# Three input transposes of a graph network moved from TensorE to crossbar DMAs, with a new order of work

## What was changed

The normalised input z is split in SBUF into `h_split` (high: ScalarE's relu, low: VectorE's remainder), and SyncE transposes both parts with one DMA into `hT`; likewise `h2_split` into `h2T` and `att_split` into `attT`. The six float32 transposes per graph on TensorE are gone. The two all-reduces of the weight preparation are replaced by a TensorE transpose, VectorE operations on its result, and a matmul with ones; half of the W1 products move to GpSimd. PSUM banks are dealt out anew, and the order and lags of every engine's list are new.

```diff
+            def norm1_transpose(g):
+                done(sp, s["hT_set"], g)
+                free(sp, s["xl_done"], g)
+                sp.dma_start_transpose(hT[:, g.two].rearrange("p s (k n) -> p (s k) n", n=N),
+                                       h_split[:, g.two].rearrange("p s c -> p (s c)")).then_inc(hT_here[g.two], 16)
+            def norm2_transpose(g):    # as above: h2_split -> h2T, free: qk_done, v_done
+            def att_transpose(g):      # as above: att_split -> attT, free: wo_done
...
             # SyncE
-                (e3_transpose_first, 10), (e3_transpose_last, 10), (load_adj, 2), (load_x, 0), (store, 11),
+                (e3_transpose_last, 9), (att_transpose, 10), (store, 11), (norm1_transpose, 3), (e3_transpose_first, 8),
+                (load_adj, 1), (load_x, 0), (norm2_transpose, 6),
...
             # GpSimd
-                pool.wait_ge(s["largest_set"], 2)
-                pool.partition_all_reduce(largest_all[:, 0:2], largest[:, 0:2], 128, bass.bass_isa.ReduceOp.max).then_inc(s["largest_all_set"], 1)
...
             # ScalarE
             def relu1(g):
-                done(act, s["t1_done"], g)
-                free(act, s["xl_done"], g)
-                act.activation(hT[:, g.two, 0, :], T1[:, 0:D], ACT.Relu).then_inc(s["hT_high"], 1)
+                done(act, s["z_set"], g)
+                wait(act, hT_here[g.two], g.dma2 - 16)
+                act.activation(h_split[:, g.two, 0, :], z[:, g.two, 0, :], ACT.Relu).then_inc(s["hT_high"], 1)
...
             # VectorE
             def relu1_low(g):
                 done(dve, s["hT_high"], g)
-                free(dve, s["xl_done"], g)
-                remainder(hT[:, g.two, 1, :], T1[:, 0:D], hT[:, g.two, 0, :], "hT_set")
+                wait(dve, hT_here[g.two], g.dma2 - 16)
+                remainder(h_split[:, g.two, 1, :], z[:, g.two, 0, :], h_split[:, g.two, 0, :], "hT_set")
...
-                (relu1_low, 5), (v_low, 10), (xl2_evac, 8), (norm1_apply, 4), (gat2_scores, 8), (norm1_moments, 2),
-                (gat2_recip, 8), (qk_low, 9), (variance1, 2), (gat1_scores, 6), (elu, 7), (residual1, 8), (mha_max, 9),
-                (norm2_moments, 8), (ab_high, 5), (variance2, 8), (gat1_recip, 6), (att_low, 11), (ab_low, 5), (xl_evac, 5),
-                (norm2_apply, 8), (ab2_evac, 7), (att_norm, 10), (residual2, 11), (relu2_low, 8),
+                (xl2_evac, 6), (relu2_low, 7), (ab_high, 4), (v_low, 9), (ab_low, 4), (xl_evac, 4), (gat2_scores, 6),
+                (mha_max, 8), (att_low, 10), (relu1_low, 3), (residual2, 11), (norm1_moments, 2), (gat1_scores, 4), (elu, 5),
+                (gat2_recip, 6), (variance1, 2), (residual1, 6), (norm2_moments, 6), (variance2, 6), (qk_low, 7),
+                (ab2_evac, 5), (norm2_apply, 6), (gat1_recip, 4), (att_norm, 9), (norm1_apply, 2),
...
             # TensorE
+            def spread_largest(n, first, last, count):
+                pe.wait_ge(s["ident_set"], 5)
+                pe.wait_ge(s["ones_set"], 4)
+                pe.wait_ge(s["largest_set"], count)
+                rows = last - first
+                pe.transpose(S[0:rows, n, 0:128], largest[:, first:last], ident[:, :]).then_inc(s["largest_turned"], 1)
+                pe.wait_ge(s["largest_diag_set"], n + 1)
+                pe.matmul(S[:, n, 128:128 + rows], ones[0:rows, :], largest_diag[0:rows, first:last], start=True, stop=True).then_inc(s["largest_spread"], 1)
+                pe.wait_ge(s["power_set"], 2 * n + 1)
...
-            def norm1_transpose(g):
...
-                for k in range(KD):
-                    ins = pe.transpose(T1[:, k * N:(k + 1) * N], z[:, g.two, 0, k * 128:(k + 1) * 128], ident[:, :])
-                ins.then_inc(s["t1_done"], 1)
...
-                (scores1_mask, 6), (transpose_ab, 6), (transpose1, 7), (scores2, 8), (qk, 9), (scores1, 6), (aggregate1, 7),
-                (transpose2, 8), (scores3_mask, 9), (scores3_first, 9), (aggregate2, 8), (scores3_last, 9), (project1, 5),
-                (att_transpose, 11), (project2, 7), (mha_av, 10), (project_out, 11), (norm1_transpose, 4),
-                (norm2_transpose, 8), (project_v, 9),
-            ], graphs))
+                (scores3_mask, 8), (scores3_first, 8), (scores2, 6), (scores3_last, 8), (transpose_ab, 4), (transpose1, 5),
+                (scores1_mask, 4), (scores1, 4), (project_out, 11), (aggregate1, 5), (transpose2, 6), (project_v, 8), (qk, 7),
+                (aggregate2, 6), (project2, 5), (mha_av, 9), (project1, 3),
+            ], graphs), before={0: lambda: spread_largest(0, 0, 2, 2), 4: lambda: spread_largest(1, 2, 6, 3)})
```

More of the change, by code:

```diff
@@ L174, in gnn_kernel @@
         bank = ctx.enter_context(nc.psum_tensor("bank", [128, 8, 512], F32))
[L175 to L190, removed]
+        XL = bank[:, 0:2, :]
+        ABT = bank[:, 2, 0:N // 2].bitcast(F16)
+        Z = bank[:, 3]
+        ET = bank[:, 6]
+        O1 = bank[:, 1]
+        X2 = bank[:, 6]
+        Z2 = bank[:, 7]
+        ET2 = bank[:, 6]
+        O2 = bank[:, 2]
+        QK = bank[:, 7]
+        V = bank[:, 3]
+        S = bank[:, 4:6, :]
+        AV = bank[:, 2]
         WO = bank[:, 0]
-        names = """ident_set ones_set pick_set w1_in w2_in proj_in w1_prod w1_set w2_prod w2_set largest_set largest_all_set power_set scale_set q_power_set w_scaled
+        names = """ident_set ones_set pick_set w1_in w2_in proj_in w1_prod w1_set w2_prod w2_set largest_set largest_turned row_largest_set largest_diag_set largest_spread power_set scale_set q_power_set w_scaled
             w1_high w1_low split_high split_low b1_plus_one w2_summed shift2_set
@@ L205, in gnn_kernel @@
         e3T_here = [sem(f"e3T_here{i}") for i in range(4)]
+        hT_here = [sem(f"hT_here{i}") for i in range(2)]
+        h2T_here = [sem(f"h2T_here{i}") for i in range(2)]
+        attT_here = [sem(f"attT_here{i}") for i in range(2)]
         stored = [sem(f"stored{i}") for i in range(4)]
@@ L234, in load_x @@
             def load_x(g):
[L235 removed]
+                if g.n < 3:
                     return
@@ L240, in load_adj @@
             def load_adj(g):
+                if g.n == 0:
+                    return
                 free(sp, s["masks_set"], g, 4)
@@ L252, in e3_transpose @@
                                        e3_split[:, g.two, half].rearrange("p s h n -> p (s h n)")).then_inc(e3T_here[2 * half + g.two], 16)
+            def norm1_transpose(g):
[4 more added lines that the diff above has]
+            def norm2_transpose(g):
+                done(sp, s["h2T_set"], g)
+                free(sp, s["qk_done"], g)
+                free(sp, s["v_done"], g)
+                sp.dma_start_transpose(h2T[:, g.two].rearrange("p s (k n) -> p (s k) n", n=N),
+                                       h2_split[:, g.two].rearrange("p s c -> p (s c)")).then_inc(h2T_here[g.two], 16)
+            def att_transpose(g):
+                done(sp, s["attT_set"], g)
+                free(sp, s["wo_done"], g)
+                sp.dma_start_transpose(attT[:, g.two].rearrange("p s (k n) -> p (s k) n", n=N),
+                                       att_split[:, g.two].rearrange("p s c -> p (s c)")).then_inc(attT_here[g.two], 16)
             def e3_transpose_first(g):
@@ L258, in e3_transpose_last @@
                 e3_transpose(g, 1, "e3_low_last")
-            sp.dma_start(x_in[:, 0, :], x[0]).then_inc(x_here[0], 16)
+            for n in range(2):
+                sp.dma_start(x_in[:, n, :], x[n]).then_inc(x_here[n], 16)
             for k in range(KD):
@@ L295, in _, with picks @@
             pool.memset(ab_split[:, :, :], 0.0).then_inc(s["ab_zero"], 1)
[L296 to L302, removed]
+            def picks():
+                pool.memset(pick[:, :, :, :], 0.0).then_inc(s["pick_set"], 1)
+                for n in range(4):
+                    side, row = pick[:, n % 2].rearrange("p (a c) m -> p a c m", a=2), 2 * H * (n // 2) + 2 * (n % 2)
+                    pool.wait_ge(s["pick_set"], n + 1)
+                    pool.affine_select(out=side, in_=side, compare_op=ALU.not_equal, fill=1.0, base=-row,
+                                       pattern=[[-H, 2], [-1, 2], [0, 128]], channel_multiplier=1).then_inc(s["pick_set"], 1)
             def products_w1():
-                pool.wait_ge(s["largest_set"], 2)
-                pool.partition_all_reduce(largest_all[:, 0:2], largest[:, 0:2], 128, bass.bass_isa.ReduceOp.max).then_inc(s["largest_all_set"], 1)
+                pool.wait_ge(s["w1_in"], 16 * 5)
+                for k in range(KD):
+                    pool.tensor_tensor(prod[:, 2 * k + 1, :].rearrange("p (a c) -> p a c", a=2), w1[:, k, :, 0:HF // 2],
+                                       att1[:, 1, :].rearrange("p (a c) -> p a c", a=2), ALU.mult).then_inc(s["w1_prod"], 1)
             def products_w2():
@@ L375, in _ @@
             steps(lambda graphs: run([
-                (e3_last_halves, 10), (rsqrt1, 3), (masks, 4), (rsqrt2, 8), (normalise, 6), (diagonal2, 7),
```

(144 more changed lines are left out.)

40 lines of the change are left out of this document (19 added, 21 removed).

## The computation

```python
h = jnp.maximum(_layernorm(x, axis=-1), 0.0)
x = x + _L0_gnn_ref(adj, h, ...)   # two graph attention layers: 4 heads of 128 with elu, then 1 head of 256
h = jnp.maximum(_layernorm(x, axis=-1), 0.0)
x = x + _L1_gnn_ref(h, adj, ...)   # masked attention, 8 heads of 32; relu(out) @ Wo
# one graph attention layer:
xl = (x @ W).reshape(B, N, H, F)
e = leaky_relu(asrc[:, :, None, :] + adst[:, None, :, :], 0.2)
attn = softmax(where(mask, e, -1e9), axis=1)
out = einsum('bsdh,bshf->bdhf', attn, xl) + bias
```

## The kernel as it stood

| | before |
|---|---|
| median of three runs | 830.63 us (830.33 to 832.25) |
| the profiled execution | 830.55 us, span 828.7 us |
| TensorE busy | 757.9 us (91%) |
| VectorE busy | 666.2 us (80%) |
| ScalarE busy | 595.5 us (72%) |
| GpSimd busy | 504.4 us (61%) |
| DMA traffic | 59.55 MB, mean 72 GB/s |

### Profiler output for the unedited kernel

The page is one execution under the profiler, slowest core; times in us unless marked ns, Lnnn a source line. Parts: engine busy times, 40 slices in busy tenths (PEclk is TensorE's granted clock), DMA queues, the critical chain, the costliest instruction groups (busy, mean ns, idle before and its releaser), DMA issues.

```text
span 828.7 us, 27132 instructions
## 1 busy us (share of the span) xinstructions
PE 757.9 (91%) x8776; PEld 625.0 (75%) x8776; DVE 666.2 (80%) x2015; ACT 595.5 (72%) x1865; POOL 504.4 (61%) x733
## 2 busy tenths in 40 slices
PE   0128999999999999999999999999999999999983
PEld 0117788888888888888888888888888888888762
DVE  1635888888888888888888888888888898888863
ACT  0035877877787787877878777787777877787852
POOL 3245566766676666766667666676666766676441
PEclk9959999999999999999999999999999999999997
DMA  7000244324333333433343335333343333332242
GB/s 209 9 13 11 43 78 79 76 65 78 85 79 69 72 78 85 78 69 72 78 84 77 69 73 78 84 76 66 73 84 81 71 72 73 78 68 54 52 78 58
DMA packets 165976, 59.55 MB, mean 72 GB/s; under 512 B 138448, under 2 KB 165456, under 8 KB 165840
## 3 DMA queue, kind: packets, MB, share of 16 engines
q1 hardware_dynamic: 165840, 57.83, 34.4%
HBM read 15.86 MB, written 8.39 MB: 29 GB/s over the span
## 4 chain that ended last, share of the span: by engine, by line
POOL 45%; issue 41%; PE 6%; DVE 4%; DMA 1%; POOLq 1%; SPq 1%; ACT 1%; DVEq 0%; ACTq 0%
POOL e_split L343 9%; POOL e_split L341 8%; POOL eTn L333 7%; POOL rstd L355 5%; POOL mask_mha L371 5%; POOL absent L370 4%; POOL mask_gat L373 3%; POOL diag L326 3%; PE bank L769 2%; POOLq L55 1%; DMA x_in<-in_x_dram 1%; PE bank L974 1%; DVE z L597 1%; DVE top L721 1%; POOL prod L312 1%
## 5 line engine op out<-in xcount | busy, mean ns | idle before, releaser
L355 POOL TENSOR_TENSOR rstd<-var,minus_half 128x1 f32<-128x1 f32 x128 | 71.7, 560 | 239.9 <-DVE var L591 232.8
L467 ACT ACTIVATE e<-bank,nmx,q_power 128x128 f32<-128x128 f32 x512 | 185.7, 477 | 5.6 <-DVE nmx L726 5.6
L343 POOL TENSOR_TENSOR e_split<-e,e_split 128x512 f16<-128x512 f32 x128 | 153.1, 1196 | 10.3
L793 PE MATMUL bank<-w,h1T 128*128 128x258 f32 x512 | 122.3, 381 | 0.7 <-DVE shift L564 0.7
L769 PE MATMUL bank<-w_split,hT 128*128 128x260 f16 x768 | 99.5, 280 | 14.6 <-DVE hT L569 14.6
L417 ACT ACTIVATE eT<-lr,nmx 128x128 f32<-128x128 f32 x256 | 99.0, 396 | 4.4 <-DVE nmx L678 4.4
L793 PEld LDWEIGHTS bank<-w,h1T 128*128 128x128 f32 x512 | 92.2, 190 | 11.9 <-DVE shift L564 1.1
L769 PE MATMUL bank<-h2T,proj_split 128*128 128x128 f16 x1536 | 96.8, 220 | 0.2
L769 PEld LDWEIGHTS bank<-w_split,hT 128*128 128x128 f16 x768 | 71.4, 99 | 31.6 <-issue 15.0
L769 PEld LDWEIGHTS bank<-h2T,proj_split 128*128 128x128 f16 x1536 | 89.0, 98 | 1.5 <-DVE h2T L569 0.5
L486 ACT ACTIVATE attT<-bank 128x256 f16<-128x256 f32 x64 | 24.6, 385 | 88.4 <-PE bank L875 88.3
(11 more groups left out here) (118 smaller groups left out, 1991.1 us busy)
## 6 DMA issues: line engine op xcount, KB each, us to landing
x_in<-in_x_dram SPq DMA_DIRECT2D x64, 128.0 KB, 2.1
out_dram<-x_out SPq DMA_DIRECT2D x64, 128.0 KB, 1.7
adj_in<-in_adj_dram SPq DMA_DIRECT2D x64, 64.0 KB, 2.3
e3T<-e_split SPq DMA_TRANSPOSE x128, 3.1
w<-in_L_gnn_W_dram SPq DMA_DIRECT2D x2, 256.0 KB, 3.2
w<-in_L_gnn_W_dram SPq DMA_DIRECT2D x1, 512.0 KB, 6.7
att<-in_L_gnn_att_src_dram SPq DMA_DIRECT2D x1, 256.0 KB, 4.6
att<-in_L_gnn_att_dst_dram SPq DMA_DIRECT2D x1, 256.0 KB, 5.9
```

What stands on the lines that cost most here:

```text
L343: pool.tensor_tensor(e3_split[:, g.two, half, 1], e, e3_split[:, g.two, half, 0], ALU.subtract).then_inc(s[low_set], 1)
L355: pool.tensor_tensor(rstd[:, g.two, which:which + 1], var[:, g.two, which:which + 1], minus_half[:, :], ALU.pow).then_inc(s[rstd_set], 1)
L467: ins = act.activation(e3[:, g.two, h, :], S[:, h // 4, (h % 4) * N:(h % 4 + 1) * N], ACT.Exp, bias=nmx3[:, g.two, h:h + 1], scale=q_power ...
L793: ins = pe.matmul(X2[:, 0:D + 2], h1T[:, g.two, k * F:(k + 1) * F], w2[:, k, :], start=k == 0, stop=k == H - 1)
```

## A guess before measuring

TensorE was taken to bound the kernel. About 60 periods x 0.93 us = 56 us, plus 13 us at the start, gave 831 - 69 = 762 us; with half the VectorE loss avoided 756, stated as 757 us, range 735 to 785.

## On the chip

New time over old: 0.932, so faster.

The changed kernel takes 774.76 us (median of four runs, 773.94 to 774.85) against 831.21 us before: ratio 0.932, 95% interval 0.930 to 0.933, or 56.4 us less. The forecast was 757 us with a range of 735 to 785 us.

What follows compares the result with a forecast made beforehand.

Steps and rivals of the forecast that it cites:

- TensorE was the limit of the stream: Stream, 200 to 700 us: TensorE, busy all 500 us, bounds the kernel; without the transposes 10.48 us of work a graph remains.
- the price of the transposes: TensorE in the stream: three transposes per graph cost 49.2 us over 43 graphs, 1.14 us a graph, all on the path.
- the distance before: Stream of the kernel before: 43 graphs between 200 and 700 us, at 11.63 us each.
- the 56 us forecast for the stream: Stream: about 60 full periods, each 0.93 us shorter, save 56 us.
- VectorE as the second limit: Stream: VectorE keeps about 10.14 us a graph against TensorE's 10.48; two close in-order engines give 10.7 us per graph.
- SyncE has room for the new transposes: SyncE's queue in the stream: three half-width transposes at about 0.8 us each, 2.4 us a graph, fit.
- most of a step: Chain in the stream: the new stage numbers give it this much time for the added landing latency of SyncE's transposes.
- The rival forecast: SyncE's in-order waits: TensorE waits over 1.5 us a graph, 12 us a graph, about 845 us; chance of slower 0.05.
- The start: Before the stream: replacing the all-reduces starts it 15 to 20 us earlier, the longer chain returns about 5; 13 us net.
- the longer chain: Start, behind the first projection: it gives back about 5 us of the earlier start.
- half of the loss to VectorE: Stream: avoiding this much of what the two close engines lose to each other takes the forecast from 762 to 756 us.

## Looking back

### Why the prediction was right in its direction and 18 us too low

**Main cause: TensorE was the limit of the stream, and six transposes less on it are less time.** This held. TensorE was busy for all of 500 us in the stream, its busy time fell by 41.6 us with the change, and putting three pairs of unread transposes per graph back on it raised the time from 774.76 to 807.05 us. In the old order too, putting matmuls of little work in the place of the transposes saved time by itself (831.24 to 810.25 us). The second cause is the start: without the two all-reduces on GpSimd the stream began 18 us earlier.

**The step that failed: the price of the transposes.** The forecast added up the busy times of the three groups, 16.4 us each for 43 graphs, to 1.14 us per graph. Such a time runs to the end of the last matmul's record, while the next instruction has already started. By the starts, a pair holds TensorE for 0.22 us and not 0.38, so three pairs cost 0.66 us; with the pairs put back the median distance of two graphs rose by 0.65 us. A smaller slip was the distance before: 500 us over 43 whole graphs gave 11.63 us, but from start to start it was 11.55. Of the 56 us forecast for the stream, the 63 distances from the first graph to the last gave 39. The busy times of all groups of TensorE before the change add up to 695 us in that stretch of 500 us: a sum over 500 would have been the sign. The Trainium skill says in "Perfetto Trace Analysis", section "Identifying the Most-Contended Engine", that matmul busy time is not a good measure of how close a kernel is to its roofline (the limit that the hardware sets), because pipelined instructions look smaller in the trace. Here it misled too, but the groups looked larger than what they cost, with those 695 us in 500.

**VectorE as the second limit: wrong, a wait for a DMA stood there.** The forecast set 0.22 us per graph aside for VectorE. With VectorE's low parts cut to 8 columns the median distance stayed at 10.87 us and the time fell by only 6.4 us. What did cost 0.15 us per graph was the late transpose of the first normalised input: once it was issued ahead of the attention transpose and the store, the mean distance fell from 11.02 to 10.88 us and the time from 774.76 to 768.42 us. That the two sizes are close is luck.

**SyncE has room for the new transposes: right in the whole, wrong in the size.** Each was put at 0.8 us, half of a wide one, from a row in which two wide ones span 3.11 us. That row holds a gap: the two took 1.24 and 1.23 us, with 0.63 us between them. A new one took 1.19 us, nearly as long as one of twice the width. SyncE still waited for data for 92 us of the 500, but its order now mattered: "most of a step" of slack was not there for the first input, whose transpose stands behind the attention transpose (1.19 us) and the store, with one of the three or a transpose ahead of them at times held up by about 1 us. The rival forecast, that this would cost TensorE over 1.5 us a graph, was right in its mechanism and ten times too large.

**The start: right in its cause, too small.** The forecast was 15 to 20 us less 5 us for the longer chain, 13 us in the sum. With the two all-reduces alone put back the kernel took 795.0 us, 20.2 us more; the first graph came to its query and key matmuls at 82.23 us instead of 63.30, and before the change at 81.38. With the all-reduces TensorE also ran at a granted clock of 0.50 (1.2 GHz) between 40 and 60 us, where it had 1.00 without them; how much of the 20.2 us is the clock stays open.

Together: the first graph is 18 us earlier, the 63 distances are 39 us shorter, and the end is 1 us longer, which is the 56 us that the kernel gained. The distances would have been about 6 us shorter still without the waits: with the first input's transpose issued earlier they took 678.8 us instead of 684.9. The figure of 757 us counted on 62 us in the stream, 56 and half of the loss to VectorE, and on 13 us at the start. So it was some 23 us too high in the one and 4 us too low in the rest; that these partly cancel is luck.

### What to carry to other kernels

Price an instruction that is to leave a pipelined engine by the distance from its start to the next start, not by its busy time; where the groups' busy times add up to more than the stretch, they overlap. When work moves to DMAs on one queue, price the issue time per transfer and look at the order in that queue: a transfer that the limiting engine waits for goes ahead of those that nothing waits for. A one-off step ahead of the stream can cost most of its delay: GpSimd stood idle for some 26 us in all around the two all-reduces, and they cost the kernel 20.2 us.

### What the runs showed of the hardware

- A crossbar transpose of 128 x 512 float16 held the issuing engine for 1.19 us and one of 128 x 1024 for 1.25 us, so the issue time hardly depended on the width. The median from issue to landing was 2.4 to 2.8 us against 3.1 us. The Trainium skill's table in "VectorE: DVE Perf Modes", section "The three transpose paths", gives 390 ns for a 128x128 bf16 transpose on TensorE and 1309 ns by the crossbar. Here one float32 transpose on TensorE shows 0.27 us and a pair took 0.22 us from start to start, both less than the table's figure, and one DMA of four such blocks in float16 landed after 2.4 us. The DMA is the slower path here too, and it still won (774.76 us against 807.05 us with the pairs back on TensorE), since it did not use the engine that was the limit.
- With several transposes on one queue, an issue is at times held up by about 1 us, whichever instruction it is. Between 200 and 700 us of the changed kernel the store took over 1 us in 15 of 46 graphs, up to 1.83 us, instead of 0.57; with the first input's transpose ahead of it, the store did so once, and that transpose took over 1.6 us in 12 of 46, up to 2.4 us, instead of 1.19. Why was not tested.
- An all-reduce across partitions shows 0.39 us of work, but GpSimd stood idle for some 6 us ahead of it and 7 us behind it, as far as the profile times this engine; the two in the start cost the kernel 20.2 us.
